# Layer 2 attention: half of the exponentials transposed as packed bytes; three value chunks in layer 0's tail; last tile in halves

### Which function is being tuned?

```python
def _L2_xattn_ref(x, cond, Wq, bq, Wkv, bkv, Wp, bp):   # 16 heads of 16, 2,048 keys
    q, k, v = _fq_sym(q, axis=-1), _fq_sym(k, axis=-1), _fq_sym(v, axis=2)   # signed 8 bit
    attn = jax.nn.softmax(jnp.einsum('bhqd,bhkd->bhqk', q, k).astype(jnp.float32), axis=-1)
    s = jnp.max(attn, axis=-1, keepdims=True) / 255.0
    attn = jnp.clip(jnp.round(attn / s), 0.0, 255.0) * s
    out = jnp.einsum('bhqk,bhkd->bqhd', attn, v)
    return out @ Wp + bp
# the end of layer 3: both factors are rounded to blocks of 32 with a shared exponent
    inter = jax.nn.silu(_mx_linear(x, w_gate)) * _mx_linear(x, w_up)
    return _mx_linear(inter, w_down)
```

### Which lines change?

In the attention of layer 2 the second half of a unit's exponentials is written as bytes, two to a 16-bit word, so that its transpose moves 512 words of a row in place of 1,024; GpSimd then writes the bytes out as 16-bit numbers, in two copies of 128x512. GpSimd also takes over the last step of the search for the largest, as two instructions. The values are used three units later in place of two, with four buffers; the last unit, which TensorE turns, stays whole. The space comes from a buffer that layer 1's feed-forward part used for hidden values, which now lie in a PSUM bank beside the gate's. Three of the eight chunks of layer 2's values move from the router stage of layer 0 into the last units of layer 0's attention, where two groups of filler matmuls stood. In the last stage of all, the second tile is rounded in two halves, its transposes go in two lots of four, and ScalarE copies the first and VectorE the second; filler matmuls are added between the rounding steps. GpSimd's clearing of two buffers in layer 1's attention goes behind the norm.

The core of the diff (declarations, and the functions project_values and copy_values, which move from one class to another unchanged but for the place that they write, are left out):

```diff
@@ -356,7 +358,7 @@
                     def turn_normal(m):
                         if m == UNITS - 1:
                             pe.wait_ge(g("normal_made"), 2 * m + 1)
-                            keep_busy(nc, ps[:, 0, :], env.identb, 4)
+                            env.project_values(nc, pe, ps_v, 0)
...
@@ -366,7 +368,7 @@
 
                     def score(m):
                         if m == UNITS - 1:
-                            keep_busy(nc, ps[:, 0, :], env.identb, 4)
+                            out(m - 2)
...
+                        if m == UNITS - 2:
+                            env.project_values(nc, pe, ps_v, 1)
+
+                    def out_in_turn(m):
+                        if m != UNITS - 3:
+                            out(m)
 
                     def out(m):
 
                         grp, n = divmod(m, NT)
+                        if m == UNITS - 1:
+                            env.project_values(nc, pe, ps_v, 2)
                         pe.wait_ge(g("cat_made"), m + 1)
                         pe.wait_ge(g("p_split"), 2 * HP * (grp + 1))
                         for c in range(2 * HP):
@@ -448,6 +458,8 @@
                         nc.scalar.copy(pT[:], ps_p).then_inc(g("p_copied"), 1)
+                        if m >= UNITS - 2:
+                            env.copy_values(nc, act, env.first_values, ps_v, m - (UNITS - 2))
 
                     def scale_out(m):
                         act.wait_ge(g("o_made"), m + 1)
...
                         ins.then_inc(g("o_scaled"), 1)
+                        if m == UNITS - 1:
+                            env.copy_values(nc, act, env.first_values, ps_v, 2)
 
 
                     act.wait_ge(ident_made, 2)
...
@@ -598,7 +613,9 @@
     link(nc.vector.reciprocal(inv, low))
     link(stt(out=split(eighth), in0=split(x), scalar=F8_LEAST, in1=wide(inv), op0=ALU.mult, op1=ALU.mult, saturate=False))
     link(ts(clipped, eighth, largest * F8_LEAST, -largest * F8_LEAST, ALU.min, ALU.max))
-    return stt(out=split(out), in0=split(clipped), scalar=1.0 / F8_LEAST, in1=wide(low), op0=ALU.mult, op1=ALU.mult)
+    for part in range(parts):
+        of = slice(part * blocks // parts, (part + 1) * blocks // parts)
+        stt(out=split(out)[:, of], in0=split(clipped)[:, of], scalar=1.0 / F8_LEAST, in1=wide(low)[:, of], op0=ALU.mult, op1=ALU.mult).then_inc(made, 1)
 
 
 
@@ -1040,7 +1044,7 @@
             top, total, inv, more = (st.sb(s, [P, NT]) for s in ("top", "total", "inv", "more"))
             ps_x, ps_l, ps_t = st.ps("ps_x", [P, KD, NT, P]), st.ps("ps_l", [P, NT, E]), st.ps("ps_t", [PARTS * SLOT, NT, P], BF16)
 
-            ps_values, LOTS = st.ps("ps_values", [P, DEPTH, V_CHUNK]), (range(0, 2), range(2, 3), range(3, V_CHUNKS))
+            ps_values, LOTS = st.ps("ps_values", [P, DEPTH, V_CHUNK]), (range(V_EARLY, V_EARLY + 1), range(V_EARLY + 1, V_CHUNKS))
             names = ("gate_loaded", "h_made", "x_turned", "x_copied", "l_made", "step", "exp_made", "found", "one_made", "parts_made", "turned", "copied")
...
@@ -694,9 +712,9 @@
...
-                if j < 2:
+                if j == 1:
                     sp.wait_ge(g["v_rounded"], 2 * (j + 1))
-                else:
+                elif j == 2:
                     sp.wait_ge(g["whole"], 8)
@@ -1300,9 +1303,10 @@
 
             @block.gpsimd
             def _(pool):
+                row_norm.power(nc, env, pool)
+                pool.wait_ge(g("xh_made"), NT)
                 nc.gpsimd.memset(head_mask[:], 1.0).then_inc(g("masked"), 1)
                 nc.gpsimd.memset(values[:], 0.0).then_inc(g("cleared"), 1)
-                row_norm.power(nc, env, pool)
                 pool.wait_ge(g("masked"), 1)
                 nc.gpsimd.affine_select(out=head_mask[:], in_=head_mask[:], compare_op=ALU.is_ge, fill=0.0, base=0,
...
@@ -1877,13 +1881,13 @@
         late = env.late[:].rearrange("p (j n d) -> p j n d", j=4, n=NT)
         xh = late[:, 0]
         x_high, x_rest = (st.sb(s, [P, KD, T], F32R) for s in ("x_high", "x_rest"))
-        act_up, hidden = late[:, 1], late[:, 2]
+        act_up = late[:, 1]
...
         ps_up, ps_gate, ps_y = (st.ps(s, [P, DEPTH, BANK]) for s in ("ps_up", "ps_gate", "ps_y"))
-        ps_x = st.ps("ps_x", [P, NT, KD, P])
+        ps_x, hidden = st.ps("ps_x", [P, NT, KD, P]), ps_gate[:, :, T:2 * T]
         names = ("scale_made", "xh_made", "x_turned", "x_rounded", "x_split", "w_whole", "up_made", "gate_made", "silu_made", "hidden_made", "hid_rounded", "hid_split",
                     pe.wait_ge(w_whole, b + 1)
-                    for j, ps, read, done in ((0, ps_up, silu_made, up_made), (1, ps_gate, hidden_made, gate_made)):
+                    for j, ps, read, done in ((0, ps_up, silu_made, up_made), (1, ps_gate, hid_split, gate_made)):
@@ -2009,10 +2013,10 @@
 
 
 
-L2_LAG = 2
+L2_LAG = 3
 L2_TENSOR_ORDER = (("to_exp", 0, 0), ("to_exp", 0, 1), ("to_find", 2, 0), ("to_find", 2, 1), ("to_exp", 0, 2), ("to_exp", 0, 3),
                    ("to_find", 2, 2), ("mix", -L2_LAG), ("to_find", 2, 3))
-L2_VECTOR_ORDER = (("find", 1, 0), ("largest", 0), ("find", 1, 1), ("find", 1, 2), ("find", 1, 3))
+L2_VECTOR_ORDER = (("find", 1, 0), ("find", 1, 1), ("find", 1, 2), ("find", 1, 3))
 F16_STEP = 2.0 ** -24
...
@@ -2133,18 +2137,24 @@
             WIDE, TURNS_OUT = T_KEYS // 2, L2_LAG + 1
             UNITS = NH * NT
             LN255 = float(np.log(255.0))
-            r, rT = st.sb("r", [P, TURNS_OUT, T_KEYS], I16), st.sb("rT", [P, TURNS_OUT, NT_KEYS, P], I16)
+            r, rT = st.sb("r", [P, TURNS_OUT, WIDE], I16), st.sb("rT", [P, TURNS_OUT, NT_KEYS, P], I16)
+
+
+            packed = env.late[:, 0:T_KEYS // 2].bitcast(U8).rearrange("p (b c) -> p b c", b=TURNS_OUT)
+            words = env.late[:, T_KEYS // 2:T_KEYS].bitcast(I16).rearrange("p (b t q) -> p b t q", b=TURNS_OUT, q=P)
+            of_word = lambda v: v.rearrange("p (w a) -> p a w", a=2)
+            unpacked_as = lambda p: words[:, p].bitcast(U8).rearrange("p t (q a) -> p a t q", a=2)
             top, larger, shift = st.sb("top", [P, L2_SHIFTS, L2_QUARTERS]), st.sb("larger", [P, L2_SHIFTS]), st.sb("shift", [P, L2_SHIFTS])
             sums, total = st.sb("sums", [P, NT, NH, L2_PIECES]), st.sb("total", [P, NT, NH])
             ps_find, ps_exp = st.ps("ps_find", [P, L2_FIND_BANKS, L2_BANK]), st.ps("ps_exp", [P, L2_EXP_BANKS, L2_BANK])
             ps_o = st.ps("ps_o", [P, NT, D])
-            names = ("find_ready", "exp_ready", "topped", "larger_found", "shift_made", "exp_made", "o_made", "summed", "out_made")
-            find_ready, exp_ready, topped, larger_found, shift_made, exp_made, o_made, summed, out_made = (st.sem(s) for s in names)
+            names = ("find_ready", "exp_ready", "topped", "larger_found", "shift_made", "exp_made", "o_made", "summed", "out_made", "unpacked")
+            find_ready, exp_ready, topped, larger_found, shift_made, exp_made, o_made, summed, out_made, unpacked = (st.sem(s) for s in names)
             turned = [[st.sem(f"turned{p}{j}") for j in range(2)] for p in range(TURNS_OUT)]
-            half = lambda j: slice(j * WIDE, (j + 1) * WIDE)
             LAST, LOT = UNITS - 1, L2_SPAN // 2
             last_turned, last_copied = st.sem("last_turned"), st.sem("last_copied")
             lots = ((0, 0, L2_SPAN), (1, L2_SPAN, LOT), (2, L2_SPAN + LOT, LOT))
+            last_half = lambda j: (LAST + j) % TURNS_OUT
             last_lot = lambda bank, count: ps_find[:, bank, 0:count * P // 2].bitcast(I16).rearrange("p (t q) -> p t q", q=P)
             tiles = [q * NT_KEYS // L2_QUARTERS + t for q in L2_KEYS for t in range(NT_KEYS // L2_QUARTERS)]
             with st.block() as block:
@@ -2155,18 +2165,37 @@
                         if m >= TURNS_OUT:
 
                             sp.wait_ge(o_made, m - TURNS_OUT + 1)
-                        for j in range(2):
+                        for j, (to, of) in enumerate(((rT[:, p, 0:L2_SPAN, :], r[:, p]), (words[:, p], packed[:, p].bitcast(I16)))):
                             sp.wait_ge(exp_made, L2_PIECES * m + j + 1)
-                            sp.dma_start_transpose(rT[:, p, j * L2_SPAN:(j + 1) * L2_SPAN, :], r[:, p, half(j)]).then_inc(turned[p][j], 16)
+                            sp.dma_start_transpose(to, of).then_inc(turned[p][j], 16)
 
                 @block.gpsimd
                 def _(pool):
+                    def unpack(m):
+                        p = m % TURNS_OUT
+                        pool.wait_ge(turned[p][1], 16 * (m // TURNS_OUT + 1))
+                        if m >= TURNS_OUT:
+
+                            pool.wait_ge(o_made, m - TURNS_OUT + 1)
+                        for a in range(2):
+                            first = L2_SPAN + a * L2_SPAN // 2
+                            ins = nc.gpsimd.tensor_copy(rT[:, p, first:first + L2_SPAN // 2, :], unpacked_as(p)[:, a])
+                        ins.then_inc(unpacked, 1)
+
                     for m in range(UNITS):
```

(105 more changed lines are left out.)

28 lines of the change are left out of this document (10 added, 18 removed).

### What does the profiler show before the change?

The page is one execution under the profiler, slowest core; times in us unless marked ns, Lnnn a source line. Parts: engine busy times, 40 slices in busy tenths (PEclk is TensorE's granted clock), DMA queues, the critical chain, the costliest instruction groups (busy, mean ns, idle before and its releaser), DMA issues. The chain is left out here.

```text
span 577.4 us, 9825 instructions; the slowest of 8 cores (568.9 to 577.4 us)
## 1 busy us (share of the span) xinstructions
PE 496.2 (86%) x3162; PEld 351.8 (61%) x3164; DVE 429.6 (74%) x1096; ACT 344.5 (60%) x784; POOL 144.6 (25%) x246
## 2 busy tenths in 40 slices
PE   5899899988699999999999888878787778699954
PEld 1678788876348888878887547623333335266712
DVE  4578788877537998998996755488888864968485
ACT  4588788867237537935545533458888874635421
POOL 1155555545102421324321515100000000010000
PEclk9699999999699999999999988975667757989996
DMA  8701222291192999998993109119999992100000
GB/s 241 253 2 52 82 110 106 98 310 33 32 263 83 241 178 259 241 237 221 228 248 73 29 0 315 57 32 181 178 181 176 178 173 69 51 2 2 1 0 18
DMA packets 128563, 75.54 MB, mean 131 GB/s; under 512 B 98464, under 2 KB 124160, under 8 KB 127360
## 3 DMA queue, kind: packets, MB, share of 16 engines
q1 hardware_dynamic: 128512, 74.92, 53.8%
HBM read 51.57 MB, written 0.26 MB: 90 GB/s over the span
## 5 line engine op out<-in xcount | busy, mean ns | idle before, releaser
L2243 DVE TENSOR_REDUCE l2x_top<-l2x_ps_find 128x1 f32<-128x512 f32 x128 | 80.5, 682 | 13.6 <-PE l2x_ps_find L2177 13.4
L2228 ACT ACTIVATE l2x_r<-l2x_ps_exp,l2x_shift,l2x_q_scale 128x1024 int16<-128x1024 f32 x64 | 76.5, 1200 | 20.1 <-PE l2x_ps_exp L2177 19.8
L1215 POOL TENSOR_TENSOR l0f_half<-l0f_half,l0f_share 128x256 f32<-128x256 f32 x44 | 40.3, 922 | 105.3 <-ACT l0f_half L1207 69.3
L2177 PE MATMUL l2x_ps_find<-KT,l2x_QT 64*128 64x512 bf16 x128 | 58.4, 546 | 2.4 <-PEq L2056 1.1
L353 PE MATMUL l0x_ps<-l0x_w_buf,l0x_xs 128*128 128x256 f32 (+1 forms) x256 | 51.3, 345 | 7.1 <-ACT l0x_xs L487 3.4
L2177 PE MATMUL l2x_ps_exp<-KT,l2x_QT 64*128 64x512 bf16 x128 | 51.6, 560 | 1.1 <-ACT l2x_r L2228 1.0
L1174 PE MATMUL l0f_ps_g<-HT,l0f_up 128*128 128x256 f32 (+1 forms) x188 | 48.8, 382 | 3.1 <-ACT l0f_half L1207 1.7
L353 PEld LDWEIGHTS l0x_ps<-l0x_w_buf,l0x_xs 128*128 128x128 f32 x256 | 42.0, 200 | 13.7 <-DMA l0x_p_buf<-in_l_p 3.6
L1174 PE MATMUL l0f_ps_u<-HT,l0f_up 128*128 128x256 f32 (+1 forms) x188 | 48.6, 381 | 0.1
L1186 PE MATMUL l0f_ps_y<-l0f_down,l0f_hid 128*128 128x256 f32 (+1 forms) x188 | 47.8, 379 | 0.0
L323 POOL TENSOR_TENSOR l0x_rstd<-l0x_var,minus_half 128x3 f32<-128x3 f32 x32 | 27.4, 855 | 66.8 <-DVE l0x_var L503 66.8
(11 more groups left out here) (504 smaller groups left out, 1136.9 us busy)
## 6 DMA issues: line engine op xcount, KB each, us to landing
l0f_up<-in_l0f_up SPq DMA_DIRECT2D x23, 512.0 KB, 6.2
l0x_w_buf<-in_l_w SPq DMA_DIRECT2D x8, 1024.0 KB, 7.1
l0f_down<-in_l0f_down SPq DMA_DIRECT2D x23, 256.0 KB, 6.4
l0x_p_buf<-in_l_p SPq DMA_DIRECT2D x8, 512.0 KB, 8.5
l3x_wo<-in_l3x_o SPq DMA_DIRECT2D x1, 2048.0 KB, 13.2
CT<-in_ctxT SPq DMA_DIRECT2D x1, 1792.0 KB, 20.3
l1f_up<-in_l1f_upT SPq DMA_DIRECT2D x1, 1024.0 KB, 10.4
l1f_up<-in_l1f_gateT SPq DMA_DIRECT2D x1, 1024.0 KB, 13.6
```

Of the source, the lines that this page charges most:

```text
L1215: nc.gpsimd.tensor_tensor(half[:, b % HALF, :], half[:, b % HALF, :], share[:], ALU.mult).then_inc(half_made, 1)
L2177: return nc.tensor.matmul(bank, QT[rows, h, n * P:(n + 1) * P], KT[rows, h, first:first + L2_BANK], start=True, stop=True)
L2228: nc.scalar.activation(r[:, m % TURNS_OUT, half(k)], scores, ACT.Exp, scale=q_scale[:, n, h:h + 1], bias=shift[:, p:p + 1], accum_out=sums ...
L2243: nc.vector.tensor_reduce(top[:, p, i:i + 1], ps_find[:, at % L2_FIND_BANKS, :], AX.X, ALU.max).then_inc(topped, 1)
```

### What were the times without the change?

| | before |
|---|---|
| time, median of 3 | 580.94 us |
| the profiled execution: its time, its span | 579.12 us, 577.4 us |
| spans of the 8 cores | 568.9 to 577.4 us |
| busy: PE, PEld, DVE, ACT, POOL | 496.2, 351.8, 429.6, 344.5, 144.6 us |
| granted TensorE clock, mean of the 8 cores | 0.884 to 0.901 |
| attention of layer 2: first and last start of its exponentials | 384.9 and 477.4 us |

### What did the forecast say?

The prediction took the DMA transposes' queue, busy 100.6%, to bound layer 2's attention. Its terms, 8 + 1 + 1 - 1 = 9 us, taken from 580.9 us gave 572 us, range 563 to 581.

### Did it help?

Slower: a run takes 0.6% more time than it did.

The changed kernel takes 582.89 us (median of 20 runs) where the kernel before takes 579.89 us (20 runs on the same chips). The ratio is 1.006, 95% interval 1.0038 to 1.0082, so the change makes the kernel slower by about 3.5 us. 572 us had been forecast. In some executions of any of these kernels the cores of one die run at a lower granted clock and the time is some per cent longer; the ratios leave these executions out, while the medians are of all, so a ratio need not be the quotient of the two medians beside it.

A forecast was written before the change was run, and what follows sets the result against it.

The forecast's parts named there:

- 8 us in layer 2's attention: Layer 2's attention: a unit settles near 2.75 us in place of 3.0 us, 32 x 0.25 = 8 us gained.
- 1 us at the end: Last stage: half of the 1.05 us of transposes and half of the 1.02 us copy leave the chain, 1 us.
- 1 us from the value chunks: Layer 0's tail: value chunks fill places where TensorE ran fillers and shorten the router stage, 1 us gained.
- 1 us in layer 1: Layer 1's feed-forward part: the gate's matmuls wait for a later step, costing about 1 us.
- the transposes' queue: Layer 2's attention: a quarter fewer bytes cut its 3.0 us a unit to some 2.3 us, less than ScalarE needs.
- the strongest way to a slower kernel: Layer 2's attention: unpacking holds up the next shift, unit 3.3 us, 10 us more, 589 us; slower by over 1% 0.10.
- copies half as dear again as the nearest row: GpSimd's unpacking, slower case: byte copies cost half more than the row's 414 ns for 256 elements gives by proportion.
- The 4.7 us of small reductions: Layer 2's attention: VectorE loses 4.7 us of small reductions; what is added falls on GpSimd.

### Why was the prediction wrong?

The forecast was 572 us, a gain of 9 us, in four terms: 8 us in layer 2's attention, 1 us at the end and 1 us from the value chunks, less 1 us in layer 1. Measured was a loss, ratio 1.006 (1.0038 to 1.0082), about 3.5 us.

**The main cause.** The 8 us in layer 2's attention did not come, because the stage hung on the number of transposes that SyncE issues and not on their bytes, and because the new work in GpSimd's order held up ScalarE; and the reordered tail of layer 0's attention cost 4.0 us, which made a loss of it. The attention's 32 units, each a head and a tile of 128 rows, took 98.3 us where they had taken 97.7 (means of the 8 cores).

**The step that failed first** was that the transposes' queue, which a unit kept busy for 3.0 us, would need only some 2.3 us with a quarter fewer bytes. The DMA engines' share of the stretch did fall, from 100.6% to 80.3%. But each transpose is also issued by SyncE, and an issue took 1.26 us for 1,024 words of a row and 1.27 us for 512. The change halves the size of one of a unit's two transposes and keeps their number, so SyncE's issues took 82.9 us of a stretch of 90.9 us, where they had taken 85.6 us of 91.6 us, and a unit came every 2.94 us where it had come every 2.96 us. How much of the 2.96 us was owed to the data and how much to the issues before the change is not shown: both were nearly full. With unpacking one turn later and layer 0's old order the 32 units took 94.4 us and the kernel 0.991 of the time before; with all of a unit turned by one issue on top of that (the same bytes, 1.44 us an issue) they took 88.9 us, and the kernel 0.9854. That is 8.8 us less than before the change, about the gain forecast for this stage. The forecast took the engines' share as the one limit; the other, beside it, stands in SyncE's own timeline.

On this the Trainium skill's page "DMA: Bandwidth & Descriptors", section "Rules for kernel authors", advises to coalesce many small transfers into one, and says that below 64 KB most of what is paid is overhead. Here the runs agree with the advice, and it held above that size too: the packed transposes carry 128 rows of 1,024 bytes, 131 KB, and joining them with the other half was still worth 5.5 us.

**GpSimd's order.** That GpSimd's unpacking waits for its transpose and holds up the next shift was named as the strongest way to a slower kernel, and given 10 us, with copies half as dear again as the nearest row. The copies were cheaper, 611 ns against the 830 ns taken; a unit's unpacking, search and shift take 2 x 611 + 359 + 283 + 265 = 2.13 us. What was dear is that GpSimd waits for a transpose with the next shift behind it: 21.6 us of waiting there, and ScalarE waited 14.4 us for shifts. Unpacking one turn later took ScalarE's wait away and brought the stage from 98.3 to 94.4 us; giving VectorE its reduction back in place of that brought it to 94.9 us. In both kernels SyncE's issues then stood with hardly a gap (83.0 us of 87.6 and of 88.0), so these 4 us are what the mechanism cost ahead of that limit, and not 10. The 4.7 us of small reductions that VectorE was relieved of, by contrast, were worth nothing: with the reduction back on VectorE the stage was shorter.

**The value chunks** of layer 2, moved into the tail of layer 0's attention and taken as a gain of 1 us, are the second step that failed. The forecast weighed the chunks and not the products with the output weights that changed places beside them. These were put ahead of the last unit's scores, where fillers had stood; they wait for VectorE (2.62 us idle on one core), the scores wait behind them, and on six of eight cores the tail took 15.1 to 17.7 us; on core 4 the clock was granted at 0.52 behind that idle time, that is near 1.2 GHz, where the tail of before ran at 1.00, 2.4 GHz. From the last normalising to the last rounded product the tail took 12.0 us before and 16.0 us after, in the mean. With only that order put back it took 12.6 us and the kernel 0.996 (0.9925 to 0.9995) of the time before. The router stage (from its normalised rows to its last copy) did become shorter, by 4.6 us, but 3.1 us of that were lost in the gap behind it. On core 0 SyncE's last load of the stage was issued until 164.89 us, and the next stage began at 165.31 us; before, ScalarE's last copy ended at 167.60 us and the next stage began at 168.04 us. That the stage now ends with its loads is read from these times; no run took it apart.

**The end** was forecast as 1 us and gave 2.5 us. The mechanism was right and its size too small. Beside the halves of the transposes and the copy (0.64 and 0.43 us) half of the last rounding left the chain (1.24 to 0.70 us), and the clock was up: the eight last products took 1.07 us in place of 1.90 us, with the granted clock 1.00 (2.4 GHz) from 575.0 us on where it was 0.50 (1.2 GHz) before. The filler matmuls that the change adds between the rounding steps stand just ahead of it; no run left them out, so that they brought the clock is likely and not shown.

**Layer 1's feed-forward part** was to lose 1 us by the later wait of the gate's matmuls. It took 21.4 us, 21.7 before, so no loss is to be seen.

With one issue a unit the stage is close to what ScalarE allows. A unit then comes every 2.59 us, and in the middle of the stage ScalarE, with 1.20 us for each half of a unit, is busy 70.5 us of 75 on core 4 (62.1 before). The rest of the 88.9 us is the start and the end of the stage.

Open stays why some issues of a transpose take 2 to 3 us, in every kernel here, the one before too. Also not shown is why the slowest core lost 3 us when the mean of the cores lost 0.4 us. The 0.4 us comes from the two profiled executions alone: over the 19 executions of the changed kernel that its ratio uses the mean of the cores is 574.1 us, and over 33 of the kernel before, on another chip, 572.7 us, so that the mean may have lost more. The tail's loss also differs from core to core (2.2 to 5.7 us), which goes in that direction.

### What carries over to other kernels?

A queue that is full has two limits, the time of its data and the time of its issues. Before bytes are cut, lay the issuing engine's timeline beside the DMA share, and if the issues stand back to back (here 85.6 us of 91.6), make fewer of them and not smaller ones. Work handed to an idle engine is not free if it waits in that engine's order ahead of something that others need (here 3.9 us): put the wait behind, a turn later. A filler in TensorE's order may be replaced by real work only if that work is ready there, because what stands behind it inherits its wait.

### What did the runs show of the hardware?

- SyncE's issue of a DMA transpose from SBUF to SBUF costs nearly the same for 512, 1,024 and 1,536 16-bit words of 128 rows: 1.27, 1.26 and 1.44 us (medians). With the DMA engines at 100.6% of the stretch, before the change, the median for 1,024 words was 1.32 us on core 2, where it is 1.26 us at 80.3%; with the few issues of over 2 us counted in, the mean was 1.38 us.
- GpSimd takes 611 ns for a copy of 128x512 bytes, read at a stride of two, to 16-bit numbers, against 414 ns for a conversion of 128x256 32-bit numbers.
- ScalarE writes 128x1024 exponentials as bytes at a stride of two in 1,199 ns, as 16-bit whole numbers in 1,202 ns: the type and the stride made no difference here.
- GpSimd's maximum of three values of a row took 359 ns and of two 283 ns, where VectorE's reduction of four took 146 ns before the change.
